# Part of the pair products with the batch on partitions, summed by ScalarE and VectorE

### Which function is being tuned?

```python
e = stack([tbl_f[ids[:, f]] for f in range(32)], axis=1)      # 512 x 32 x 64
row, col = triu_indices(32, k=1)                               # 496 pairs of fields
z = einsum('bni,oni,bno->bn', e[:, row], kernel, e[:, col])    # 512 x 496
h = concatenate([z, dense_ctx], axis=1)                        # 512 x 512
h = maximum(h @ W_top1 + b_top1, 0)                            # 512
h = maximum(h @ W_top2 + b_top2, 0)                            # 256
y = h @ W_top3                                                 # 512 x 1
```

### Which lines change?

From block 8 on, the pairs with the eight fields of blocks 4 to 7 are made the other way round: a slice of 128 of the batch is the stationary operand, the weights of eight pairs the moving one, and `u_ps` has the batch on partitions. The gathered rows of blocks 4 to 7, kept untransposed, are the multiplicand. Each of these 32 tiles (8 blocks x 4 batch slices) needs sums along the free axis: three slices in four by ScalarE (sixteen activations with an accumulator output), the fourth by one VectorE reduction. The 128 rows that result are transposed at the end as the fourth bank of `z`. Two half tiles are joined into one ("last"), a burst of sums starts whenever eight units are ready, the transposes of blocks are moved between a product burst and a burst of sums, and the last product goes to four column groups.

```diff
+def mixed_fields(p):
+
+    a, b, c, d = range(4 * p, 4 * p + 4)
+    return ((a, c), (a, d)) if p % 2 else ((b, c), (b, d))
+
+
 def tile_units(k, j):
 
-    if j == "single":
-        return [(1, 2 * k - 1, (2 * k - 2, 2 * k + 1))]
+    p = k // 2
+    if j == "last":
+        return [(0, 4 * (p - 1), mixed_fields(p - 1)[1]), (1, 4 * p + 1, mixed_fields(p)[1])]
     if j == "cross":
-        return [(0, 2 * k, (2 * k - 2, 2 * k - 1)), (1, 2 * k + 1, (2 * k - 2, 2 * k))]
+        return [(0, 2 * k, (2 * k - 2, 2 * k - 1)), (1, 2 * k + 1, mixed_fields(p)[0])]
     return [(side, 2 * k + side, (2 * j, 2 * j + 1)) for side in range(2)]
...
+KEPT = range(4, 8)
+KEPT_FIELDS = 2 * len(KEPT)
+ROWS_FROM = KEPT.stop
+
+
+def block_tiles(k):
+
+    columns = [j for j in range(k // 2 * 2) if k < ROWS_FROM or j not in KEPT]
+    columns += ["cross"] * (k % 2) + ["last"] * (k % 4 == 3)
+    if k < ROWS_FROM:
+        return columns
+    every = len(columns) // BT
+    tiles = []
+    for n, j in enumerate(columns):
+        if n % every == 0 and n // every < BT:
+            tiles.append(("rows", n // every))
+        tiles.append(j)
+    return tiles
+
+
+TILES = [(k, j) for k in range(NK) for j in block_tiles(k)]
+NT = len(TILES)
+FIRST = [sum(t[0] < k for t in TILES) for k in range(NK + 1)]
+IN_ROWS = [isinstance(j, tuple) for _, j in TILES]
+
+ROWS_SUM = {m: "dve" if TILES[m][1][1] == BT - 1 else "act" for m in range(NT) if IN_ROWS[m]}
+ROWS_COUNT = {m: sum(ROWS_SUM[i] == ROWS_SUM[m] for i in ROWS_SUM if i <= m) for m in ROWS_SUM}
+ROWS_LAST = {e: sum(x == e for x in ROWS_SUM.values()) for e in ("act", "dve")}
...
+P_SLOTS = 10
+U_SLOTS = 3
+ROW_SLOTS = 7
...
-        if m % BURST == BURST - 1:
-            stop = FIRST_UNIT[m - BEHIND] // GROUPS * GROUPS
+        stop = FIRST_UNIT[max(m - BEHIND, 0)] // GROUPS * GROUPS
+        if stop - at >= 2 * BURST or m == BURST - 1:
             edge = (at // BANK_UNITS + 1) * BANK_UNITS
-            at = max(at, min(stop, edge))
+            at = min(stop, edge)
         stops.append(at)
...
+JUST_IN_TIME = {7: 2, 8: 2, 9: 3, 10: 3}
 for _k in range(HOT_BLOCKS, NK):
-    PE_AHEAD[FIRST[_k] - LEAD].append(("transpose", _k))
-    ACT_AHEAD[FIRST[_k] - LEAD].append(("whole", _k))
+
+    _m = FIRST[_k] - JUST_IN_TIME[_k] if _k in JUST_IN_TIME else max([m for m in BURSTS if m < FIRST[_k]], default=-1)
+    if _m < 0:
+        PE_AHEAD[0].append(("transpose", _k))
+    else:
+        PE_BETWEEN[_m].append(("transpose", _k))
+    ACT_AHEAD[_m + 1].append(("whole", _k))
     if _k % 2 == 1:
-        ACT_AHEAD[FIRST[_k] - LEAD].append(("mixed", _k // 2))
+        ACT_AHEAD[_m + 1].append(("mixed", _k // 2))
+for _m in ROWS_SUM:
+    if ROWS_SUM[_m] == "act":
+        ACT_AHEAD[_m + 1].append(("rows", _m))
...
+        def slot_free(engine, m):
+
+            old = m - P_SLOTS
+            if old >= 0:
+                if IN_ROWS[old]:
+                    engine.wait_ge(rows_summed[ROWS_SUM[old]], ROWS_COUNT[old])
+                else:
+                    engine.wait_ge(summed, -(-FIRST_UNIT[old + 1] // GROUPS))
...
+            def sum_rows(m):
+                k, (_, t) = TILES[m]
+                act.wait_ge(prod_done, m + 1)
+                for side in range(2):
+                    for r in range(KEPT_FIELDS):
+                        z_at = (2 * (k - ROWS_FROM) + side) * KEPT_FIELDS + r
+                        mine = prod[:, m % P_SLOTS, side, r * D:(r + 1) * D]
+                        last = nc.scalar.activation(mine, mine, ACT.Identity,
+                                                    accum_out=z_rows_sb[:, t, z_at:z_at + 1])
+                last.then_inc(rows_summed["act"], 1)
...
+            act.wait_ge(rows_turned, 1)
+            nc.scalar.copy(z[:, BANKS - 1, :], t_ps[:]).then_inc(bank_out, 1)
             act.wait_ge(summed, NU // GROUPS)
-            nc.scalar.copy(z[:, BANKS - 1, :], z_ps[:]).then_inc(bank_out, 1)
+            nc.scalar.copy(z[:, COLUMN_BANKS - 1, :], z_ps[:]).then_inc(bank_out, 1)
...
-            nc.scalar.copy(y[:], t_ps[0:1, :]).then_inc(y_done, 1)
+            nc.scalar.copy(y[:], t_ps[:, 0:P]).then_inc(y_done, 1)
...
+                if IN_ROWS[m]:
+                    t = j[1]
+                    mine = kept[:, t:t + 1, :, :].rearrange("p t r d -> p t (r d)").broadcast_to([P, 2, B])
+                    nc.vector.tensor_tensor(made, have, mine, ALU.mult).then_inc(prod_done, 1)
+                    if ROWS_SUM[m] == "dve":
+                        z_at = 2 * (k - ROWS_FROM) * KEPT_FIELDS
+                        dve.wait_ge(prod_done, m + 1)
+                        nc.vector.tensor_reduce(z_rows_sb[:, t, z_at:z_at + 2 * KEPT_FIELDS],
+                                                made.rearrange("p s (r d) -> p (s r) d", d=D),
+                                                mybir.AxisListType.X, ALU.add).then_inc(rows_summed["dve"], 1)
+                elif j == "last":
+
+                    nc.vector.tensor_tensor(made, have, mixed[:, :, 1, :], ALU.mult).then_inc(prod_done, 1)
...
+                k, j = TILES[m]
+                at = weights(k, KEPT.start, len(KEPT)) if IN_ROWS[m] else weights(k, j)
                 if m == FIRST[k]:
                     pe.wait_ge(e_done, k + 1)
                 if m >= U_SLOTS:
                     pe.wait_ge(prod_done, m - U_SLOTS + 1)
-                for side, c, _ in UNITS[m]:
-                    own = slice(side * D, (side + 1) * D)
-                    last = nc.tensor.matmul(u_ps[:, m % U_SLOTS, side, :], w[own, m, :], e_pair[own, c // 2, :],
-                                            start=True, stop=True)
+                if IN_ROWS[m]:
+                    t = j[1]
+                    for side in range(2):
+                        own = slice(side * D, (side + 1) * D)
+                        last = nc.tensor.matmul(u_ps[:, m % U_SLOTS, side, :], e_pair[own, k, t * P:(t + 1) * P],
+                                                w[own, at:at + len(KEPT), :].rearrange("p m n -> p (m n)"),
+                                                start=True, stop=True)
+                else:
+                    for side, c, _ in UNITS[m]:
+                        own = slice(side * D, (side + 1) * D)
+                        last = nc.tensor.matmul(u_ps[:, m % U_SLOTS, side, :], w[own, at, :], e_pair[own, c // 2, :],
+                                                start=True, stop=True)
...
+                for _, n in PE_BETWEEN[m]:
+                    transpose_fields(n)
                 sum_units(at, STOPS[m])
                 at = STOPS[m]
...
+            for engine, n in ROWS_LAST.items():
+                pe.wait_ge(rows_summed[engine], n)
+            for t in range(BT):
+                last = nc.tensor.transpose(t_ps[:, t * P:(t + 1) * P], z_rows_sb[:, t, :], ident_sb)
+            last.then_inc(rows_turned, 1)
...
+                for q in range(GROUPS):
+                    last = nc.tensor.matmul(t_ps[GROUP * q:GROUP * (q + 1), 0:P], w3_sb[:, n, :],
+                                            h2[:, n, q * P:(q + 1) * P],
+                                            start=n == 0, stop=n == H2 // P - 1)
```

More of the change, by code:

```diff
@@ L39 @@
 HC = 8
-ID_SLOTS = [0, 1, 2, 8, 9, 10]
+PIECES = [(k, j) for k in range(NK)
+          for j in list(range(k // 2 * 2)) + ["cross"] * (k % 2) + ["last"] * (k % 4 == 3)]
+PIECE_AT = {piece: n for n, piece in enumerate(PIECES)}
+NW = len(PIECES)
+KEPT = range(4, 8)
[20 more added lines that the diff above has]
+ROWS_LAST = {e: sum(x == e for x in ROWS_SUM.values()) for e in ("act", "dve")}
+UNITS = [[] if IN_ROWS[m] else tile_units(k, j) for m, (k, j) in enumerate(TILES)]
+FIRST_UNIT = [sum(map(len, UNITS[:m])) for m in range(NT + 1)]
+UNIT_AT = [(m, n) for m in range(NT) for n in range(len(UNITS[m]))]
+NU = FIRST_UNIT[NT]
+CHUNKS = [0, 4] + list(range(8, NW, 8)) + [NW]
+CHUNK_OF = [max(n for n, first in enumerate(CHUNKS) if first <= m) for m in range(NW)]
+P_SLOTS = 10
+U_SLOTS = 3
+ROW_SLOTS = 7
+ID_SLOTS = [1, 2, 3, 4, 5, 6]
+RING = [k for k in range(HOT_BLOCKS, NK) if k not in KEPT]
+RING_SLOT = {k: n % ROW_SLOTS for n, k in enumerate(RING)}
 GROUPS, GROUP = 4, P // 4
 BANKS = 4
+COLUMN_BANKS = BANKS - 1
 BANK_UNITS = P // 2
-assert 2 * NU + DENSE == BANKS * P
+assert 2 * NU + DENSE == COLUMN_BANKS * P
+assert (NK - ROWS_FROM) * 2 * KEPT_FIELDS == P
 BURST, BEHIND = 4, 1
@@ L68 @@
 STOPS = burst_stops()
-BANK_FULL = [next(m for m in range(NT) if STOPS[m] >= BANK_UNITS * (q + 1)) for q in range(BANKS - 1)]
-LEAD = 2
+BANK_FULL = [next(m for m in range(NT) if STOPS[m] >= BANK_UNITS * (q + 1)) for q in range(COLUMN_BANKS - 1)]
+BURSTS = [m for m in range(NT) if STOPS[m] > (STOPS[m - 1] if m else 0)]
 PE_AHEAD = [[] for _ in range(NT + 1)]
+PE_BETWEEN = [[] for _ in range(NT + 1)]
 ACT_AHEAD = [[] for _ in range(NT + 1)]
@@ L105, in tower @@
         rows = sb("rows", [P, ROW_SLOTS, BT, 2, D])
+        kept = sb("kept", [P, BT, KEPT_FIELDS, D])
```

(100 more changed lines are left out.)

### What does the profiler show before the change?

One profiled execution on the slowest core, in us unless ns is written; L12 is line 12 of the kernel. 1 busy time (PEld: TensorE's weight loads), 2 busy tenths in 40 slices (PEclk: granted clock), 3 DMA queues, 4 the chain that ended last, 5 costly groups with the idle time before them and its releaser, 6 DMA issues.

```text
span 240.1 us, 2982 instructions
## 1 busy us (share of the span) xinstructions
PE 230.3 (96%) x1200; PEld 87.7 (37%) x1200; DVE 165.7 (69%) x185; ACT 36.1 (15%) x53; POOL 100.1 (42%) x108
## 2 busy tenths in 40 slices
PE   0799999999999999999999999999999999999996
PEld 0466643333333333433333333333332333333441
DVE  0799757776777878798788698788687777860000
ACT  2000451400400040001300003000000400000223
POOL 0777777777777777777777600000000000000000
PEclk9999999999999999999999999999999999999999
DMA  6999998111111111111111100000000000000000
GB/s 169 383 382 389 383 385 277 30 25 30 27 27 30 22 27 30 27 27 23 29 27 29 27 3 0 0 3 0 0 0 3 0 0 0 3 0 0 1 0 0
DMA packets 8928, 16.92 MB, mean 70 GB/s; under 512 B 2610, under 2 KB 3394, under 8 KB 8915
## 3 DMA queue, kind: packets, MB, share of 16 engines
q1 hardware_dynamic: 5298, 13.16, 15.3%
q0 software_dynamic: 3328, 3.41, 6.7%
q10 hardware_dynamic: 288, 0.17, 0.2%
HBM read 16.73 MB, written 0.00 MB: 70 GB/s over the span
## 4 chain that ended last, share of the span: by engine, by line
PE 96%; DMA 2%; ACT 0%; DVE 0%; ACTq 0%; issue 0%
PE u_ps L342 49%; PE z_ps L362 24%; PE u_ps L316 7%; PE u_ps L370 6%; PE t_ps L327 3%; PE u_ps L402 3%; PE t_ps L316 3%; DMA consts_sb<-in_consts 2%; PE t_ps L408 1%; PE z_ps L359 0%; ACT y L266 0%; DVE prod L282 0%; ACTq L221 0%
## 5 line engine op out<-in xcount | busy, mean ns | idle before, releaser
L304 DVE TENSOR_TENSOR prod<-u_ps,e_pair 128x1024 f32<-128x1024 f32 x112 | 130.3, 1218 | 32.4 <-PE u_ps L342 29.0
L342 PE MATMUL u_ps<-e_pair,w 64*128 64x512 f32 x496 | 121.0, 607 | 0.0
L214 POOL DMA_INDIRECT rows<-in_tbl,idx x104 | 99.9, 960 | 36.7 <-issue 31.4
L342 PEld LDWEIGHTS u_ps<-e_pair,w 64*128 64x128 f32 x496 | 46.3, 186 | 66.4 <-issue 40.5
L362 PE MATMUL z_ps<-prod,consts_sb 128*32 128x512 f32 x496 | 59.8, 598 | 0.0
L362 PEld LDWEIGHTS z_ps<-prod,consts_sb 128*32 128x32 f32 x496 | 12.8, 109 | 42.3 <-issue 26.4
L232 ACT COPY e_pair<-t_ps 128x512 f32<-128x512 f32 x14 | 8.2, 585 | 117.6 <-PE t_ps L327 113.6
L282 DVE TENSOR_SCALAR prod<-rows,consts_sb 128x512 f32<-128x512 int32 x48 | 20.7, 495 | 6.8 <-DMA consts_sb<-in_consts 6.2
L316 PE MATMUL u_ps<-prod,h 128*64 128x512 f32 x64 | 16.3, 660 | 7.6 <-DVE prod L282 7.6
L316 PEld LDWEIGHTS u_ps<-prod,h 128*64 128x64 f32 x64 | 9.5, 152 | 13.5 <-DMA h<-in_hot 7.6
L370 PE MATMUL u_ps<-z,w_sb 128*128 128x512 f32 x32 | 14.3, 599 | 0.0
(11 more groups left out here) (19 smaller groups left out, 25.8 us busy)
## 6 DMA issues: line engine op xcount, KB each, us to landing
w<-in_kp SPq DMA_DIRECT2D x15, 512.0 KB, 15.5
rows<-in_tbl,idx POOLq DMA_INDIRECT x104, 2.5
rows<-in_hot_ids SPq DMA_DIRECT2D x6, 256.0 KB, 6.1
h<-in_hot SPq DMA_DIRECT2D x3, 512.0 KB, 6.8
w_sb<-in_w SPq DMA_DIRECT2D x1, 1024.0 KB, 18.6
w<-in_kp SPq DMA_DIRECT2D x2, 256.0 KB, 9.1
w_sb<-in_w SPq DMA_DIRECT2D x1, 512.0 KB, 17.9
consts_sb<-in_consts ACTq DMA_DIRECT2D x1, 100.0 KB, 5.8
```

The source lines that it names most:

```text
L214: nc.gpsimd.indirect_dma_start(out=rows[:, k % ROW_SLOTS, t, c % 2, :], out_offset=None, in_=tables[order[c]], in_offset=bass.IndirectOffs ...
L304: nc.vector.tensor_tensor(made, have, e_pair[:, j:j + 1, :].broadcast_to([P, 2, B]), ALU.mult).then_inc(prod_done, 1)
L342: last = nc.tensor.matmul(u_ps[:, m % U_SLOTS, side, :], w[own, m, :], e_pair[own, c // 2, :], start=True, stop=True)
```

### What were the times without the change?

| what | before |
|---|---|
| time, median of 3 runs | 242.5 us (241.92 to 242.67) |
| profiled execution: time, span | 242.0 us, 240.1 us |
| TensorE matmuls, busy | 230.3 us (96%) |
| VectorE, busy | 165.7 us (69%) |
| ScalarE, busy | 36.1 us (15%) |
| GpSimd (gathers), busy | 100.1 us (42%), none after slice 23 of 40 |
| granted TensorE clock | 1.00 of full speed |

### What was predicted before the run?

The prediction took TensorE to bound the kernel, busy 230.3 of 240.1 us. Savings of 22 to 23 us on its chain gave 220 us; 8 us charged for stalls made 228 us, range 219 to 240.

### Faster or slower?

Change in run time: -0.46%.

The kernel takes 240.78 us (median of 11 runs, 239.87 to 242.29) against 242.24 us before in the same comparison (241.31 to 243.01): a ratio of 0.9954, 95% interval 0.9935 to 0.9973. It is faster by half a per cent where 6% were forecast.

A forecast was written before the change was run, and what follows sets the result against it.

The forecast's parts named there:

- The sums leave TensorE's chain: From block 8 on: 64 of 248 units leave TensorE's summing matmuls, 13.7 us; about 94 tiles leave TensorE about 119 us.
- The small sums' price: ScalarE's 64-element sums in 24 row tiles: guessed 270 ns each with accumulator read, 4.3 us a tile, 104 us in all.
- The slower outcome: Small sums of 350 ns or more: blocks 8 to 13 wait for ScalarE, some 29 us, about 248 us; chance slower 0.13.
- 8 us of stalls: Charge for waits at blocks 8 to 10, where the opening copy queues behind ScalarE's sums, and for VectorE: 8 us.
- 118 us against TensorE's 119: From block 8 on: VectorE's 1.155 us a tile plus eight reductions of about 1.1 us, 118 us, against TensorE's about 119.
- 22 to 23 us, so 220 us if nothing else binds: TensorE's chain: savings on sums, half tiles, bursts, transposes and last product, less 1 us for row-sum transposes: 22 to 23 us.

### Why was the prediction wrong?

**The main cause.** The change takes 16 us of work out of TensorE's stage and gives nearly all of it back as waits, the largest single part behind ScalarE's in-order queue. In the kernel as changed, the small ScalarE copies that TensorE needs (a block's transposed rows, on which its products depend) were queued behind the sums of up to three row tiles (the tiles with the batch on partitions), 3.8 us each; TensorE stood still for 4.86 and 2.50 us and ran at half its clock after each, some 3.1 us more. With only the order changed (these copies, the transposes that feed them and one copy of finished sums moved ahead of row sums) and all work done, the kernel took 233.88 us instead of 240.78; with ScalarE's sums left out it took 233.47. So ScalarE's order costs 6.9 of the 7.3 us that its sums cost, and its work by itself 0.4 us.

**The sums leave TensorE's chain: right.** The prediction gave TensorE about 119 us of its own from block 8 on. With the sums of both engines left out and the row products cut short, so that TensorE works nearly alone, that stage took 120.8 us, against 137.0 before. What no longer held is that TensorE alone bounds the kernel: with all work done the stage took 137.7 us.

**The small sums' price: nearly right.** The prediction put a sum of 64 elements with its accumulator read at 270 ns, extrapolating from larger copies. They come 240 ns apart (sixteen in 3.8 us): the activation is 240 ns long and the read, 187 ns, overlaps its neighbours. The slower outcome that the prediction allowed for, sums of 350 ns, did not come about. The Trainium skill, "ScalarE: Activation LUTs", under "What ACT_TABLE_LOAD costs", gives an activation with immediate scale and bias 186 ns and 0.833 ns per element; by an estimate from it 64 elements take 239 ns, and the trace's 240 agrees. It gives no time for the accumulator read.

**"8 us of stalls": the step that failed most.** The prediction charged 8 us for all stalls, at blocks 8 to 10 and at VectorE; the runs show 15.4. It named the first mechanism, the copy that opens the next block queued behind ScalarE's sums, and the 7.4 us of waits there alone are almost the whole charge. But the charge was to cover VectorE as well, and it left out the clock. The runs price it one cost at a time, from TensorE nearly alone upwards: 225.42 us; with VectorE's products of row tiles whole, 4.1 us more; with its eight reductions, 3.9 more; with ScalarE's sums as queued, 7.3 more: 15.4 us in all, not 8. Of the 12.8 us between the forecast 228 and the measured 240.78, that makes 7.4; the other 5.4 are the base of 220 us, below. VectorE was seen to need 118 us against TensorE's 119, and running two engines at 99% of each other got no price of its own: TensorE makes a product tile in 0.86 us, VectorE takes 1.13, and three buffers (slots) of `u_ps` lie between. Before, four tiles were followed by 1.85 us of sums in which VectorE caught up; after, from block 10 on, five to seven tiles run between two bursts of sums, and TensorE reaches the slots' end in nearly every burst. TensorE's timeline of one burst of six tiles, kernel after:

```profile
132.96 1.99 PE L465 MATMUL u_ps<-e_pair,w 64*128 64x512 f32 x8
134.78 1.02 PE L459 MATMUL u_ps<-w,e_pair 64*128 64x512 f32 x4
135.64 2.04 PE L465 MATMUL u_ps<-e_pair,w 64*128 64x512 f32 x8
137.77 1.13 PE L459 MATMUL u_ps<-w,e_pair 64*128 64x512 f32 x4
138.83 2.35 PE L485 MATMUL z_ps<-prod,consts_sb 128*32 128x512 f32 x16
```

From its start to the next sums it takes 5.87 us; with the sums of both engines left out and the row products short, the same six tiles took 5.50. With ScalarE's order put right, 8.5 us of stalls are left (233.88 against 225.42 us): that is about the figure charged, but nearly all of it VectorE's, so the agreement would be luck.

**"22 to 23 us, so 220 us if nothing else binds": over by 5.** TensorE nearly alone measured 225.42 us. Of the shortfall, 1.8 us lie in the stage (120.8 us where about 119 were forecast). The rest lies outside it: with 18 us of the gain in the stage (137.0 to 119), 4 to 5 were left for the time before and after it, and the traces show 0.5. Before the stage, block 8 starts 1.0 us earlier, at 76.1 instead of 77.1 (75.2 to 76.4 in the traces of the experiments): the transposes, moved earlier, begin with a wait of 0.77 us for a ScalarE copy and meet block 5's gathered rows 1.17 us before they land. The rest after the stage is 0.4 us longer. The timeline of the end, before and after:

```profile
219.41 1.07 PE L362 MATMUL z_ps<-prod,consts_sb 128*32 128x512 f32 x8
...
238.57 0.31 SPq L200 DMA_DIRECT2D out_y<-y  x1
```

```profile
219.18 1.92 PE L485 MATMUL z_ps<-prod,consts_sb 128*32 128x512 f32 x16
...
237.53 0.43 PE L544 MATMUL t_ps<-h,w_sb 128*32 128x128 f32 x8 [0.42 <-ACT h L360]
238.02 0.27 ACT L363 COPY y<-t_ps 128x128 f32<-128x128 f32 x1 [0.55 <-PE t_ps L544]
238.31 0.64 SPq L279 DMA_DIRECT2D out_y<-y  x1
```

Eight more summing records are left for the end (1.92 us against 1.07), from the store's issue to the end of the span it is 2.05 us with four rows where it was 1.55 with one, and together they eat the 0.9 us that the split last product and its copy save (1.63 us from its start to the store's issue, 2.51 before). That the earlier transposes cost the early waits was read from the traces, not tried by itself; what the 1.8 us in the stage are was not separated.

### What carries over to other kernels?

Moving work to an engine that is 15% busy is free only if nothing that the bounding engine waits for stands behind it in that engine's queue: list every small copy of that engine on the critical chain, opening copies and bank copies alike, and place it ahead of the bulk. Moving the opening copies alone showed little here (239.31 us); moving the bank copy as well brought nearly all of it (233.88 us). Where a second engine comes within a few per cent of the bounding one, price the waits between them (here 8 us of a 120 us stage) instead of taking the larger of two sums. Longer bursts went with more of it: against short row products, full ones cost a burst of five tiles at most 0.16 us and one of six 0.27 to 0.51 us. That is read from the traces of the two runs without row sums; burst length was not varied by itself.

### What did the runs show of the hardware?

- The read of ScalarE's accumulator is an instruction of its own, 187 ns for one element a partition, but most of it overlaps the activations around it: pairs come 240 ns apart, where one after the other would be 427.
- VectorE's reduction of 1024 elements to 16 costs 1220 ns, as much as a product of 1024 elements (1218 ns), though it reads SBUF and writes almost nothing.
